# Reciprocal and ctx copies earlier in VectorE's and ScalarE's order, and twelve slots in place of ten, in a cross-attention kernel

## The chip, the cores and the metric

One core of a Trainium2 chip runs the kernel. Its engines are TensorE (PE in the profile; PEld are its weight loads), VectorE (DVE), ScalarE (ACT), GpSimd (POOL) and SyncE (SP), which here issues every DMA. The metric is the time of one execution on the device in microseconds (us), as the median of several runs.

## The reference

For each of 64 batches, 512 queries (x) attend to 77 keys that are also the values (ctx), width 512, all fp32:

```python
scores = jnp.einsum('brd,bfd->brf', H_real, H_fake)
weights = jax.nn.softmax(scores, axis=-1)
context = jnp.einsum('brf,bfd->brd', weights, H_fake)
return H_real + context
```

H_real is x (64, 512, 512), H_fake is ctx_1024 (64, 77, 512). Per batch 1.049 MB of x and 77 x 512 x 4 bytes = 0.158 MB of ctx are read, and 1.049 MB are written.

## The kernel before

The host lays x and ctx out with the width on the partitions, so that a batch's x is one tile `x_sb` of 128 partitions x 2048 (four row tiles T, four chunks C of the width). There are `UNROLL` = 10 slots of `x_sb` and `ctxT_sb`, and batch b lives in slot b mod 10 from its load to its store; the result is added in place. All other tiles are doubled by the parity of the batch, but the PSUM banks `pT_ps`, `ctx_ps` and the four `context` banks exist once.

Each engine runs its own list of steps t (`steps`, L138): three steps ahead, then a hardware loop whose body is `UNROLL` steps, then the rest. `PEEL` = 63 mod UNROLL and `ROUNDS` = 63 // UNROLL are the steps ahead and the number of rounds. No scheduler is at work: the order of each engine is the order of the code, and semaphores join the engines. What happens in step t:

- SP (L167) waits until the four chunks of batch t - 2 are added and stores it (L174). Then it waits until the store of the slot wanted next has landed (L178, which the profile counts to L153) and loads batch t + `AHEAD` (ctx L153, x L155), with AHEAD = UNROLL - 3. The first UNROLL batches are loaded ahead of step 0, so the first load within the steps is that of batch UNROLL, in step 3. The last two batches are stored by chunk (L165).
- PE (L298): `turn_ctx` (L271) transposes ctx of batch t - 1 into `ctx_ps`, after `low_ctx` of the batch before has read that bank; `score` (L261) multiplies x by ctx for batch t; `turn_probs` (L281) transposes the probabilities of t - 1 into `pT_ps`; `attend` (L294) multiplies for t - 2 into the four `context` banks, each once its add for the batch before is done.
- ScalarE (L349): `high_ctx` copies `ctx_ps` of t - 1 rounded to fp32r into two stacks (two copies, L317), `high_probs` does so with `pT_ps` (one copy), `exponentiate` (L345) takes the exponentials of the scores of t with their row sums, and `complete_probs` (L335, recorded as L317) copies `pT_ps` once more, after `low_probs1`.
- VectorE (L415): `low_ctx` and `low_probs0`/`low_probs1` (recorded as L379) compute what the rounding lost, `find_max` (L405) the row maxima of t, `invert_sum` (L413) the reciprocal of the row sums of t, and `add` (L374) adds one chunk of context t - 2 to `x_sb`.
- POOL (L223): `normalise` (L219) multiplies the exponentials of t by the reciprocals into `probs`, then `arrange_ctx` (L202 to L204) arranges ctx of t + 1 in `ctx_cols`.

The high and low parts are stacked so that fp32r matmuls give nearly fp32 results.

Of the kernel before, what the change touches and what calls it, by code (L numbers as in the profile page):

```python
# [39 lines left out]
AX = mybir.AxisListType  # L40

P = 128
UNROLL = 10
Q = 32
H = 64
AHEAD = UNROLL - 3
DMA = 16
# [3 lines left out]
class Batch:  # L51


    def __init__(self, i, offset):
        assert offset >= 0
        self.index = i * UNROLL + offset
        self.slot = offset % UNROLL
        self.parity = offset % 2
        self.round = i + offset // UNROLL
        self.offset = offset  # L60


def cross_attention(nc, xT, ctxT, outT):
    B, _, T, C, _ = xT.shape
    K = ctxT.shape[3]
    R = T * P
    Z = K - 2 * Q
    assert 0 < Z and 2 * Z <= Q and R == C * P
    assert UNROLL % 2 == 0 and 2 < AHEAD and C * R * 4 <= 4 * 2048


    PEEL = (B - 1) % UNROLL
    ROUNDS = (B - 1) // UNROLL
    assert PEEL >= 3 and ROUNDS >= 2

    with ExitStack() as stack:
# [58 lines left out]
        def tiles(bank):  # L135
            return bank[:, 0:T * K].rearrange("p (t k) -> p t k", t=T)

        def steps(engine, step, end, rounds=ROUNDS):  # L138

            for t in range(PEEL):  # L140
                step(0, t)
            with engine.Fori(0, rounds) as i:
                for u in range(UNROLL):
                    step(i, PEEL + u)
            for t in range(PEEL + rounds * UNROLL, end):
                step(0, t)
# [166 lines left out]
        @block.scalar  # L313
        def _(act):
            def copy(out, in_):

                return nc.scalar.activation(out, in_, ACT.Copy)  # L317

            def high_ctx(b):
                stack0, stack1 = ctx[b.parity]  # L320
                act.wait_ge(ctx_turned, b.index + 1)
                if b.offset >= 2:

                    act.wait_ge(context_ready, b.index * C - C)
                copy(stack0[:], ctx_ps[:])
                copy(stack1[3 * Q:P, :], ctx_ps[Q:2 * Q, :]).then_inc(ctx_high_ready, 1)

            def high_probs(b):
                act.wait_ge(probs_turned, b.index + 1)
                copy(pT[b.parity][1][:], pT_ps[:]).then_inc(probs_high_ready, 1)  # L330

            def complete_probs(b):

                act.wait_ge(probs_low_ready, b.index + 1)
                copy(pT[b.parity][0][0:K, :], pT_ps[0:K, :]).then_inc(probs_stacked, 1)  # L335

            def exponentiate(b):

                act.wait_ge(neg_max_ready, b.index + 1)
                if b.offset >= 2:  # L340

                    act.wait_ge(probs_ready, b.index - 1)
                s = b.parity
                for r in range(T):
                    last = nc.scalar.activation(exps[s][:, r, :], tiles(scores[s])[:, r, :], ACT.Exp,  # L345
                                                bias=neg_max[s][:, r:r + 1], accum_out=row_sum[s][:, r:r + 1])
                last.then_inc(exps_ready, 1)

            def step(i, t):  # L349
                if t >= 1:  # L350
                    high_ctx(Batch(i, t - 1))
                    high_probs(Batch(i, t - 1))
                exponentiate(Batch(i, t))
                if t >= 1:
                    complete_probs(Batch(i, t - 1))

            steps(act, step, end=B)
            high_ctx(Batch(0, B - 1))
            high_probs(Batch(0, B - 1))
            complete_probs(Batch(0, B - 1))  # L360

        @block.vector
        def _(dve):

            nc.vector.memset(ones[:].bitcast(F32), 1.0).then_inc(ones_ready, 1)  # L365
            for s in range(2):
                for tile in (probs[s][:, :, K + Z:3 * Q], ctx_cols[s][:, :, K + Z:3 * Q], ctx[s][1][2 * Q:3 * Q, :].bitcast(F32)):
                    nc.vector.memset(tile, 0.0).then_inc(pads_zeroed, 1)

            def add(b, c):  # L370

                dve.wait_ge(context_ready, b.index * C + c + 1)
                x = x_sb[b.slot][:, :, c, :]
                nc.vector.tensor_tensor(x, context[c][:].rearrange("p (t r) -> p t r", t=T), x,  # L374
                                        ALU.add).then_inc(chunk_added, 1)

            def low(out, value, high):

                return nc.vector.tensor_tensor(out, value, high.bitcast(F32), ALU.subtract)  # L379

            def low_ctx(b):
                stack0, stack1 = ctx[b.parity]
                if b.offset >= 2:

                    dve.wait_ge(context_ready, b.index * C - C)
                dve.wait_ge(ctx_high_ready, b.index + 1)
                low(stack1[0:K, :], ctx_ps[0:K, :], stack0[0:K, :]).then_inc(ctx_low_ready, 1)

            def low_probs0(b):
                stack0, stack1 = pT[b.parity]  # L390
                dve.wait_ge(probs_high_ready, b.index + 1)
                low(stack0[2 * Q:P, :], pT_ps[2 * Q:P, :], stack1[2 * Q:P, :]).then_inc(probs_low0_ready, 1)

            def low_probs1(b):
                stack1 = pT[b.parity][1]

                dve.wait_ge(probs_low0_ready, b.index + 1)
                low(stack1[3 * Q:P, :], pT_ps[Q:2 * Q, :], stack1[Q:2 * Q, :]).then_inc(probs_low_ready, 1)

            def find_max(b):  # L400
                dve.wait_ge(scores_ready, b.index + 1)
                if b.offset >= 2:

                    dve.wait_ge(exps_ready, b.index - 1)
                nc.vector.tensor_reduce(neg_max[b.parity][:], tiles(scores[b.parity]), AX.X, ALU.max,  # L405
                                        negate=True).then_inc(neg_max_ready, 1)

            def invert_sum(b):
                dve.wait_ge(exps_ready, b.index + 1)
                if b.offset >= 2:  # L410

                    dve.wait_ge(probs_ready, b.index - 1)
                nc.vector.reciprocal(inv_sum[b.parity][:], row_sum[b.parity][:]).then_inc(inv_sum_ready, 1)  # L413

            def step(i, t):  # L415
                if t >= 1:
                    low_ctx(Batch(i, t - 1))
                find_max(Batch(i, t))

                if t >= 2:  # L420
                    add(Batch(i, t - 2), 0)
                if t >= 1:
                    low_probs0(Batch(i, t - 1))
                if t >= 2:
                    add(Batch(i, t - 2), 1)
                if t >= 1:
                    low_probs1(Batch(i, t - 1))
                invert_sum(Batch(i, t))
                if t >= 2:
                    for c in range(2, C):  # L430
                        add(Batch(i, t - 2), c)

            steps(dve, step, end=B - 1)

            low_ctx(Batch(0, B - 2))
            find_max(Batch(0, B - 1))
            low_probs0(Batch(0, B - 2))
            low_probs1(Batch(0, B - 2))
            invert_sum(Batch(0, B - 1))
            for c in range(C):  # L440
                add(Batch(0, B - 3), c)
            low_ctx(Batch(0, B - 1))
            for c in range(2):
                add(Batch(0, B - 2), c)
            low_probs0(Batch(0, B - 1))
            low_probs1(Batch(0, B - 1))
            for c in range(2, C):
                add(Batch(0, B - 2), c)
            for c in range(C):
                add(Batch(0, B - 1), c)  # L450
# [24 lines left out]
```

## Time and profile before

| | |
|---|---|
| median of 3 runs | 385.67 us (382.24 to 388.24) |
| the profiled execution | 383.9 us |
| its span, first to last instruction | 382.1 us |
| PE busy | 343.5 us (90%) |
| DVE busy | 336.5 us (88%) |
| ACT busy | 230.0 us (60%) |
| POOL busy | 134.1 us (35%) |
| mean granted TensorE clock | 0.987 |

"Busy" is the time in which an engine executes; PE's is modelled, since matmuls are pipelined. Rows of groups give busy time, mean ns of one instruction, and the idle time before them with the engine whose work ended it. A DMA share of 1 means that all 16 DMA engines had a packet under way all the time; it can come out a little over 1. A granted clock of 1.00 is TensorE's upper level, 2.4 GHz, and 0.50 the lower, 1.2 GHz. Line numbers are those of the kernel before.

### The profile page before, as it was taken

What the parts mean: (1) busy time and instruction counts of PE and PEld (TensorE: products, weight loads), DVE (VectorE), ACT (ScalarE), POOL (GpSimd) and SP (SyncE); (2) the same over time, 40 slices, a digit from 0 to 9 for tenths busy, and PEclk for the clock granted to TensorE, in tenths of its full rate; (3) what the DMA queues carried; (4) which work ended last, traced back from release to release, by engine and by line L of the source; (5) the groups of instructions that cost most, each with busy time, mean ns of one, the idle gap of its engine ahead of it and who ended that gap; (6) DMA issues with size and microseconds to landing.
All of it is one profiled execution on the core that took longest, in us unless ns stands there. A gap on an engine that the chain in (4) does not pass through costs nothing.

```text
span 382.1 us, 14042 instructions
## 1 busy us (share of the span) xinstructions
PE 343.5 (90%) x5132; PEld 294.9 (77%) x5132; DVE 336.5 (88%) x583; ACT 230.0 (60%) x769; POOL 134.1 (35%) x390
## 2 busy tenths in 40 slices
PE   8799999999999999999999999999999999999963
PEld 6687887778778788788788787877878878878842
DVE  1499999999999999999999999999999999999993
ACT  1666666665665756756666666566575665666650
POOL 1423433433432442442343343343244244234320
PEclk9999999999999999999999999999999999999995
DMA  7999899999999999999999999999999999999998
GB/s 239 418 413 409 285 422 399 407 382 360 388 383 366 364 359 378 383 372 415 395 403 389 376 401 394 405 405 392 404 385 384 349 342 352 400 364 376 404 410 257
DMA packets 32031, 144.52 MB, mean 378 GB/s; under 512 B 3216, under 2 KB 15504, under 8 KB 16016
## 3 DMA queue, kind: packets, MB, share of 16 engines
q1 hardware_dynamic: 32016, 144.32, 99.3%
q8 instruction: 9, 0.15, 0.1%
q14 instruction: 6, 0.05, 0.0%
HBM read 77.20 MB, written 67.11 MB: 378 GB/s over the span
## 4 chain that ended last, share of the span: by engine, by line
issue 65%; POOL 24%; PE 3%; DVE 2%; DMA 2%; POOLq 1%; SPq 1%; ACT 0%; DVEq 0%
POOL probs L219 12%; POOL ctx_cols L202 6%; POOL ctx_cols L204 4%; POOL ctx_cols L203 3%; DMA x_sb<-xT 2%; PE context L294 2%; DVE pT L379 1%; DVE x_sb L374 1%; PE scores L261 1%; PE pT_ps L281 1%; POOLq L209 1%; ACT pT L317 0%; SPq L159 0%; SPq L153 0%; DVE inv_sum L413 0%
## 5 line engine op out<-in xcount | busy, mean ns | idle before, releaser
L374 DVE TENSOR_TENSOR x_sb<-context,x_sb 128x512 f32<-128x512 f32 x256 | 170.6, 688 | 5.1 <-PE context L294 1.1
L219 POOL TENSOR_TENSOR probs<-exps,inv_sum 128x308 f32<-128x308 f32 (+2 forms) x192 | 82.8, 460 | 231.3 <-DVE inv_sum L413 231.3
L317 ACT ACTIVATE pT<-pT_ps 128x512 fp32r<-128x512 f32 (+1 forms) x128 | 76.2, 595 | 133.5 <-DVE pT L379 90.1
L261 PE MATMUL scores<-ctxT_sb,x_sb 128*64 128x77 f32 x4096 | 152.3, 231 | 1.4 <-DMA x_sb<-xT 1.4
L261 PEld LDWEIGHTS scores<-ctxT_sb,x_sb 128*64 128x64 f32 x4096 | 142.3, 136 | 12.8 <-issue 12.8
L294 PE MATMUL context<-pT,ctx 128*128 128x512 f32 x512 | 135.4, 407 | 3.7 <-DVE x_sb L374 3.7
L294 PEld LDWEIGHTS context<-pT,ctx 128*128 128x128 f32 x512 | 92.3, 191 | 21.1 <-issue 4.1
L379 DVE TENSOR_TENSOR pT<-pT_ps,pT 64x512 fp32r<-64x512 f32 (+1 forms) x128 | 88.5, 691 | 4.8 <-ACT pT L317 0.7
L345 ACT ACTIVATE exps<-scores,neg_max 128x77 f32<-128x77 f32 x256 | 79.7, 325 | 7.8 <-DVE neg_max L405 7.8
L317 ACT ACTIVATE ctx<-ctx_ps 128x512 fp32r<-128x512 f32 (+1 forms) x128 | 74.9, 585 | 0.8
L281 PE MATMUL pT_ps<-identity,probs 128*128 128x128 f32 x256 | 41.9, 286 | 26.6 <-POOL probs L219 26.6
L379 DVE TENSOR_TENSOR ctx<-ctx_ps,ctx 77x512 fp32r<-77x512 f32 x64 | 44.0, 687 | 19.2 <-ACT ctx L317 19.2
L281 PEld LDWEIGHTS pT_ps<-identity,probs 128*128 128x128 f32 x256 | 26.9, 140 | 36.5 <-POOL probs L219 36.2
L345 ACT ACTIVATION_READ_ACCUMULATOR exps<-scores,neg_max 128x1 f32 x256 | 52.3, 204 | 0.0
L271 PE MATMUL ctx_ps<-identity,ctx_cols 128*128 128x128 f32 x256 | 38.4, 272 | 0.0
L271 PEld LDWEIGHTS ctx_ps<-identity,ctx_cols 128*128 128x128 f32 x256 | 31.6, 140 | 8.2
L405 DVE TENSOR_REDUCE neg_max<-scores 128x4 f32<-128x308 f32 x64 | 29.8, 465 | 7.1 <-PE scores L261 7.1
L202 POOL COPY ctx_cols<-ctxT_sb 128x308 f32<-128x308 f32 x64 | 28.5, 445 | 1.6 <-DMA ctxT_sb<-ctxT 1.6
L204 POOL COPY ctx_cols<-ctxT_sb 128x128 f32<-128x128 f32 x64 | 18.8, 294 | 0.0
L203 POOL COPY ctx_cols<-ctxT_sb 128x52 f32<-128x52 f32 x64 | 14.6, 228 | 0.0
L413 DVE RECIPROCAL inv_sum<-row_sum 128x4 f32<-128x4 f32 x64 | 11.4, 178 | 3.4 <-ACT exps L345 1.4
L244 PE MATMUL context<-ones 128*128 128x512 f32 x12 | 5.5, 642 | 1.5 <-DVE ones L365 1.5
(12 smaller groups left out, 7.8 us busy)
## 6 DMA issues: line engine op xcount, KB each, us to landing
x_sb<-xT SPq DMA_DIRECT2D x63, 1024.0 KB, 8.7
outT<-x_sb SPq DMA_DIRECT2D x62, 1024.0 KB, 10.4
ctxT_sb<-ctxT SPq DMA_DIRECT2D x64, 154.0 KB, 6.4
outT<-x_sb SPq DMA_DIRECT2D x8, 256.0 KB, 4.0
x_sb<-xT SPq DMA_DIRECT2D x4, 256.0 KB, 4.9
```

Source lines behind the costliest of these rows:

```text
L202: nc.gpsimd.tensor_copy(cols[:, :, 0:K], source[:])
L204: nc.gpsimd.tensor_copy(cols[:, :, 3 * Q:P], source[:, :, 0:Q]).then_inc(ctx_cols_ready, 1)
L219: last = nc.gpsimd.tensor_tensor(probs[b.parity][:, :, cols], source, scale.to_broadcast(list(source.shape)), ALU.mult)
L261: last = nc.tensor.matmul(tiles(scores[b.parity])[h, t, :], x_sb[b.slot][:, t, c, h], ctxT_sb[b.slot][:, c, :], start=(c == 0), stop=(c == ...
L271: last = nc.tensor.transpose(ctx_ps[:, c * P:(c + 1) * P], ctx_cols[b.parity][:, c, :], identity[:])
L281: last = nc.tensor.transpose(pT_ps[:, t * P:(t + 1) * P], probs[b.parity][:, t, :], identity[:])
L294: last = nc.tensor.matmul(context[c][:], ctx[b.parity][n][:, c * P:(c + 1) * P], pT[b.parity][n][:], start=(n == 0), stop=(n == 1))
L317: return nc.scalar.activation(out, in_, ACT.Copy)
L345: last = nc.scalar.activation(exps[s][:, r, :], tiles(scores[s])[:, r, :], ACT.Exp, bias=neg_max[s][:, r:r + 1], accum_out=row_sum[s][:, r ...
L374: nc.vector.tensor_tensor(x, context[c][:].rearrange("p (t r) -> p t r", t=T), x, ALU.add).then_inc(chunk_added, 1)
L379: return nc.vector.tensor_tensor(out, value, high.bitcast(F32), ALU.subtract)
L405: nc.vector.tensor_reduce(neg_max[b.parity][:], tiles(scores[b.parity]), AX.X, ALU.max, negate=True).then_inc(neg_max_ready, 1)
```

## The change

Three things are changed. Twelve slots stand in place of ten: with 64 batches PEEL stays 3, ROUNDS becomes 5 (of 12 steps) instead of 6 (of 10), and AHEAD 9 instead of 7; the core's memory holds twelve. On ScalarE `high_ctx` moves from the head of step t + 1 to step t, behind the exponentials and ahead of `complete_probs`. On VectorE `low_ctx` moves from the head of step t + 1 to the end of step t, between the last two adds, and the reciprocal moves ahead by one add and `low_probs1`.

```diff
-UNROLL = 10
+UNROLL = 12
...
             def step(i, t):
                 if t >= 1:
-                    high_ctx(Batch(i, t - 1))
                     high_probs(Batch(i, t - 1))
                 exponentiate(Batch(i, t))
+                high_ctx(Batch(i, t))
                 if t >= 1:
                     complete_probs(Batch(i, t - 1))
 
             steps(act, step, end=B)
-            high_ctx(Batch(0, B - 1))
             high_probs(Batch(0, B - 1))
...
             def step(i, t):
-                if t >= 1:
-                    low_ctx(Batch(i, t - 1))
                 find_max(Batch(i, t))
 
                 if t >= 2:
                     add(Batch(i, t - 2), 0)
                 if t >= 1:
                     low_probs0(Batch(i, t - 1))
+                invert_sum(Batch(i, t))
                 if t >= 2:
                     add(Batch(i, t - 2), 1)
                 if t >= 1:
                     low_probs1(Batch(i, t - 1))
-                invert_sum(Batch(i, t))
                 if t >= 2:
-                    for c in range(2, C):
-                        add(Batch(i, t - 2), c)
+                    add(Batch(i, t - 2), 2)
+                low_ctx(Batch(i, t))
+                if t >= 2:
+                    add(Batch(i, t - 2), 3)
 
             steps(dve, step, end=B - 1)
 
-            low_ctx(Batch(0, B - 2))
             find_max(Batch(0, B - 1))
```

One step of VectorE inside the loop, before, from `low_ctx` to the last two adds (the rows with REGISTER_ALU and ISA set up waits):

```order
L379 TENSOR_TENSOR ctx_1<-ctx_ps,ctx_0 77x512
L401 REGISTER_ALU
L405 TENSOR_REDUCE neg_max<-scores 128x4
L372 REGISTER_ALU
L374 TENSOR_TENSOR x_sb<-context,x_sb 128x4x128
L379 TENSOR_TENSOR pT_0<-pT_ps,pT_1 64x512
L372 REGISTER_ALU
L374 TENSOR_TENSOR x_sb<-context,x_sb 128x4x128
L379 TENSOR_TENSOR pT_1<-pT_ps,pT_1 32x512
L413 RECIPROCAL inv_sum<-row_sum 128x4
L372 REGISTER_ALU
L374 TENSOR_TENSOR x_sb<-context,x_sb 128x4x128
```

The same step of VectorE after the change, from `find_max` on (its lines are one lower there):

```order
L404 TENSOR_REDUCE neg_max<-scores 128x4
L371 REGISTER_ALU
L373 TENSOR_TENSOR x_sb<-context,x_sb 128x4x128
L378 TENSOR_TENSOR pT_0<-pT_ps,pT_1 64x512
L412 RECIPROCAL inv_sum<-row_sum 128x4
L371 REGISTER_ALU
L373 TENSOR_TENSOR x_sb<-context,x_sb 128x4x128
L378 TENSOR_TENSOR pT_1<-pT_ps,pT_1 32x512
L371 REGISTER_ALU
L373 TENSOR_TENSOR x_sb<-context,x_sb 128x4x128
L384 ISA
L378 TENSOR_TENSOR ctx_1<-ctx_ps,ctx_0 77x512
```

The reciprocal now stands behind one add and `low_probs0` instead of two adds and both low_probs, and `low_ctx` of the step's own batch stands ahead of the fourth add, which follows it.

One step of ScalarE inside the loop, before:

```order
L317 ACTIVATE ctx_0<-ctx_ps 128x512
L317 ACTIVATE ctx_1<-ctx_ps 32x512
L317 ACTIVATE pT_1<-pT_ps 128x512
L339 REGISTER_ALU
L345 ACTIVATE exps,row_sum<-scores,neg_max 128x77 x4
L317 ACTIVATE pT_0<-pT_ps 77x512
```

And after:

```order
L317 ACTIVATE pT_1<-pT_ps 128x512
L339 REGISTER_ALU
L345 ACTIVATE exps,row_sum<-scores,neg_max 128x77 x4
L324 ISA
L317 ACTIVATE ctx_0<-ctx_ps 128x512
L317 ACTIVATE ctx_1<-ctx_ps 32x512
L317 ACTIVATE pT_0<-pT_ps 77x512
```

The two copies of ctx moved from behind `complete_probs` of one step to ahead of it. On SP, at the end of its program, nine whole stores stand behind the last load where seven stood, and at its head two more pairs of loads:

```order
 L153 DMA ctxT_sb<-ctxT 128x308
 L155 DMA x_sb<-xT 128x2048
-L174 DMA outT<-x_sb 128x2048 x7
+L174 DMA outT<-x_sb 128x2048 x9
 L165 DMA outT<-x_sb 512x1x128 x8
```

PE's and POOL's orders within a step are as they were.

## Rows read from the trace of the kernel before

**Rows 1.** Stretches: us, busy us (instructions) of PE, PEld, DVE, ACT, POOL, granted clock, DMA share, GB/s.
```profile
5.00:30.00 25.00, 21.59 (x374) 18.59 (x373) 14.39 (x26) 12.86 (x46) 8.15 (x24) 1.00 1.02 407
...
35.00:45.00 10.00, 9.47 (x136) 8.22 (x138) 9.15 (x16) 5.86 (x23) 2.92 (x10) 1.00 0.80 284
45.00:175.00 130.00, 120.41 (x1840) 104.11 (x1838) 120.08 (x207) 82.11 (x277) 47.91 (x138) 1.00 1.01 384
175.00:290.00 115.00, 106.28 (x1638) 91.96 (x1635) 106.09 (x184) 73.17 (x243) 43.20 (x124) 1.00 1.01 395
290.00:350.00 60.00, 55.83 (x838) 48.20 (x839) 55.61 (x96) 37.67 (x129) 21.37 (x63) 1.00 1.00 367
...
360.00:365.00 5.00, 4.59 (x78) 4.02 (x77) 4.51 (x9) 2.94 (x9) 2.08 (x6) 1.00 1.02 426
...
375.00:380.00 5.00, 1.63 (x4) 0.72 (x3) 2.04 (x3) 0.00 (x0) 0.00 (x0) 0.50 1.03 298
```

**Rows 2.** The page: bytes moved by DMA over the span, and sizes of packets.
```profile
DMA packets 32031, 144.52 MB, mean 378 GB/s; under 512 B 3216, under 2 KB 15504, under 8 KB 16016
```

**Rows 3.** Waits of compute engines: who waited for whom, us in total, times, longest.
```profile
PE pT_ps L281 <- POOL probs L219: 26.6, 62, 1.1
DVE ctx L379 <- ACT ctx L317: 19.2, 63, 1.5
...
PE scores L261 <- DMA x_sb<-xT: 1.4, 1, 1.4
```

**Rows 4.** Waits of SP's queue, in the same form.
```profile
SPq L153 <- DMA outT<-x_sb: 221.3, 53, 7.9
SPq L174 <- DVE x_sb L374: 27.6, 7, 5.8
```

**Rows 5.** SP's issues in order of time (start, us), and x loads with median us to landing.
```profile
23.61 6.27 SPq L174 DMA_DIRECT2D outT<-x_sb  x2
38.02 0.36 SPq L153 DMA_DIRECT2D ctxT_sb<-ctxT  x1
...
95.16 0.33 SPq L155 DMA_DIRECT2D x_sb<-xT  x1
...
348.72 0.86 SPq L155 DMA_DIRECT2D x_sb<-xT  x1
349.63 19.58 SPq L174 DMA_DIRECT2D outT<-x_sb  x7
...
x_sb<-xT SPq DMA_DIRECT2D x63, 1024.0 KB, 8.7
```

**Rows 6.** Timeline: scores of batches 4 and 63, last context matmuls, last add.
```profile
26.64 2.38 PE L261 MATMUL scores<-ctxT_sb,x_sb 128*64 128x77 f32 x64
...
360.60 2.38 PE L261 MATMUL scores<-ctxT_sb,x_sb 128*64 128x77 f32 x64
...
372.88 3.75 PE L294 MATMUL context<-pT,ctx 128*128 128x512 f32 x8 [2.81 <-DVE x_sb L374]
...
376.67 0.69 DVE L374 TENSOR_TENSOR x_sb<-context,x_sb 128x512 f32<-128x512 f32 x1 [0.16 <-PE context L294]
```

**Rows 7.** Timeline of one step in mid-kernel, ScalarE and VectorE.
```profile
158.02 0.59 ACT L317 ACTIVATE pT<-pT_ps 77x512 fp32r<-77x512 f32 x1 [1.44 <-DVE pT L379]
158.23 1.29 DVE L374 TENSOR_TENSOR x_sb<-context,x_sb 128x512 f32<-128x512 f32 x2
...
158.51 1.18 ACT L317 ACTIVATE ctx<-ctx_ps 128x512 fp32r<-128x512 f32 x2
...
159.80 0.69 DVE L379 TENSOR_TENSOR ctx<-ctx_ps,ctx 77x512 fp32r<-77x512 f32 x1 [0.28 <-ACT ctx L317]
...
160.40 0.47 DVE L405 TENSOR_REDUCE neg_max<-scores 128x4 f32<-128x308 f32 x1
...
161.51 0.69 DVE L379 TENSOR_TENSOR pT<-pT_ps,pT 64x512 fp32r<-64x512 f32 x1
...
162.03 0.21 ACT L345 ACTIVATION_READ_ACCUMULATOR exps<-scores,neg_max 128x1 f32 x1
```

More of the change, by code:

```diff
@@ L67, in cross_attention @@
     Z = K - 2 * Q
-    assert 0 < Z and 2 * Z <= Q and R == C * P
+    assert 0 < Z and 2 * Z <= Q and R == C * P and C == 4
     assert UNROLL % 2 == 0 and 2 < AHEAD and C * R * 4 <= 4 * 2048
```

## The prediction, made before the changed kernel ran

> **What bounds the kernel now.** I read four views in this order: the stretches with their DMA share, the waits of the compute engines, the waits of SP's queue, and then one step of the loop in order of time.
>
> The stretches [rows 1]. The column to read is the DMA share: 1.01, 1.01 and 1.00 from 45 to 350 us. The 16 DMA engines always have a packet under way. Over the whole span they moved 144.52 MB at 378 GB/s [rows 2]. The rate differs by what is in flight. Loads alone run at 407 GB/s (5 to 30 us), stores alone at 426 (360 to 365). Loads and stores mixed run at 384, 395 and 367, which is (130 x 384 + 115 x 395 + 60 x 367) / 305 = 385 GB/s. One batch moves 1.049 MB in, 0.158 MB of context in and 1.049 MB out, 2.255 MB; at 385 GB/s that is 5.86 us.
>
> The compute engines [rows 3]. Scores waited for x once, 1.4 us. The waits that repeat are short: DVE for ScalarE's copies of ctx, 19.2 us in 63 times (0.30 each), PE for POOL's probs, 26.6 in 62 (0.43 each). The step is (360.60 - 26.64) / 59 = 5.66 us [rows 6], shorter than the 5.86 us that DMA needs. Both can be true only if a lead is being used up.
>
> SP's queue [rows 4]. It waited 221.3 us in 53 times for a store to land (the slot of the next load), and for DVE only 27.6 us in 7 times. So from the first reuse of a slot, SP is paced by transfers. Its issues [rows 5] show the lead: load 20 goes out at 95.16, and with 8.7 us to landing is there at 103.9; score 20 starts at 26.64 + 16 x 5.66 = 117.2, a lead of 13.3 us. Load 63 goes out at 348.72 and lands at 357.4; score 63 starts at 360.60: 3.2 us left. Loads go out every (348.72 - 95.16) / 43 = 5.90 us.
>
> The end. When load 63 has landed (357.4), stores 55 to 63 remain; SP issues seven of them behind that load [rows 5]. Seven at 426 GB/s are 17.2 us, and the last two batches, stored by chunk at 298 GB/s [rows 1], 7.0 us: 381.6, beside a span of 382.1. The last add begins at 376.67 [rows 6]; with the chunk's store it comes out at the same place. Thus two chains end together: the transfers, which never pause, and the compute chain, which had a lead. A change to one alone can't win much.
>
> **The change, part by part.**
>
> *Orders of DVE and ScalarE.* Now DVE's low_probs1 of the step releases ScalarE's complete_probs at 158.02, the two ctx copies follow from 158.51 to 159.69, and DVE, which has finished its adds, waits 0.28 us for them [rows 7]. That ring is the 5.66. Afterwards high_ctx stands behind the exponentials. These end at 162.24, before DVE's next low_probs1 releases anything (158.02 + 5.66 = 163.68), so 1.18 us of copies go into the 1.44 us in which ScalarE idles ahead of complete_probs. DVE finds ctx_ps ready: its wait of 0.30 goes, 5.66 - 0.30 = 5.36. The lower bound is PE's work, 5.66 - 0.43 = 5.23; the upper one is no gain, 5.66. I take 5.35, nearest to DVE's own work.
>
> The reciprocal moves ahead by one add and one low_probs1. Reduce begins at 160.40, low_probs0 at 161.51 and takes 0.69; the reciprocal could start near 162.23, and the last exponential's sum ends at 162.24 [rows 7]. It would wait about 0.05 us, at most 0.1; behind it wait add 1 and everything after. POOL gets it 1.4 us sooner, so PE's 0.43 us wait for probs is gone too. No instruction is added to DVE or ScalarE; the removal of one low_ctx ahead of the tail only balances the new one inside step 62. So the compute chain gains (5.66 - 5.35) x 60 = 19 us, if nothing else stops it.
>
> *Does the DMA follow?* A batch every 5.35 us wants 2.255 / 5.35 = 421 GB/s with loads and stores mixed, where 367 to 395 is what long stretches gave [rows 1]. It doesn't follow. The compute chain will eat its lead and then wait for x. Lead at batch 20: 13.3, plus about 5.4 because two stores fewer (2.1 MB at 385) stand ahead of the load with twelve slots, less 16 x 0.31 = 5.0, so 13.7 us; it shrinks by 5.90 - 5.35 = 0.55 a step and is gone after 25 steps, near batch 45. From there scores wait about 0.5 us a batch, and the step is DMA's 5.9. That swallows the gain in compute altogether; it comes back as a wait of some 9 or 10 us in total on x.
>
> *Twelve slots.* Slots don't limit now. A slot's way round: score 24 began at 26.64 + 20 x 5.66 = 139.84 and the last adds of that batch end at 158.23 + 1.29 = 159.52 [rows 7], 19.7 us; a store takes at most what store 0 took behind all the first loads, 38.02 - 23.61 = 14.4; the next load 8.7. That is 43 us, beside 10 x 5.9 = 59. Two more don't widen what is in flight either: SP still issues load t + ahead only once store t - 3 has landed, with one store behind it.
> The dip at 35 to 45 us (share 0.80, 2.0 us lost) stays, only later: SP has issued stores 0 and 1 from 23.61 on, and waits for store 0 till 38.02 with nothing but store 1 in flight [rows 5]. With twelve slots step 3 is still the first to load, behind the same two stores.
> What the slots do change is how much is mixed. Two batches' loads (2.41 MB) move to the opening, at 407 instead of 385 GB/s: 2.41 x (2.597 - 2.457) = 0.3 us. Two stores (2.10 MB) move behind the last load, at 426: 2.10 x (2.597 - 2.347) = 0.5 us. Bounds: nothing, if these phases slow by being longer; and with 367 for the mixed rate 0.6 + 0.8 = 1.4 us. I take 0.8.
> Cost: two more loads stand before store 0 in the queue, which is paid by the same bytes being gone later.
>
> *Tail.* Load 63 lands 5 to 6 us sooner, near 352. Compute needs 376.67 + 0.69 - 360.60 = 16.8 us from there, to 369; the stores 53 to 61 hold the queue until 352 - 2 + 9 x 2.46 = 372. So compute is no longer what ends last, and the DMA runs to the end.
>
> Sum: 383.9 (the profiled execution, span 382.1 and 1.8 around it) - 0.8 = 383.1. The median of the runs is 1.8 above that execution, so by it 384.9. I predict 384.
>
> By the Trainium skill (DMA: Bandwidth & Descriptors, Specifications) HBM gives one core about 358 GB/s; 144.52 MB would then take 404 us. The trace disagrees: 378 GB/s over the whole span [rows 2], 426 at best. The Trainium skill's figure for a core that streams alone (HBM Reference, Specifications (TRN2)) is about 425, and the stretch of stores alone agrees.
>
> **Rivals.**
>
> *A. The compute chain is the bound, and the DMA follows.* For it: 407 and 426 GB/s do occur, no score waited for x but the first, and a DMA share near 1 can come from packets that merely queue. Against it: a lead that shrinks from 13.3 to 3.2 us at a step of 5.66. Price: 19 us, less 1 for the tail that no step shortens: 383.9 - 18 = 366. A ceiling of 435 GB/s, which the Trainium skill states for the fabric (DMA: Bandwidth & Descriptors, Specifications), would allow it.
>
> *B. The mixed rate improves.* If stores are ready long before they can go, all 305 us could run as the stretch 175 to 290 did, at 395: 305 x (1 - 385 / 395) = 7.7 us, so 375. For it: nothing that the change touches; the stretches differ at the same compute step.
>
> *C. Slower: TensorE's clock falls while scores wait for x.* In the tail PE idled 2.81 us and then took 3.75 us for eight context matmuls at a granted clock of 0.5, the lower level, 1.2 GHz [rows 6, 1]. If that happens from batch 45 on, PE's 5.23 us of work doubles to 10.5, which is 4.6 us over DMA's 5.9, times 18 batches = 83 us: about 466. It decides as soon as PE's step at that clock is over 5.9 us, which is so at once. Against it: the waits are 0.5 us each, and from 5 to 30 us PE was busy only 21.59 of 25 us, with a granted clock of 1.00 all along [rows 1].
>
> *D. The new order doesn't shorten the step* (a wait of 0.3 us on the reciprocal in place of the old one). The time is the same 383 to 384, since DMA bounds it; only the views differ.
>
> **How the numbers follow.** DMA bound, 384: 0.80 (D within it, 0.15), with its own range 379 to 389 from the three runs before (382.2 to 388.2). A: 0.09. B: 0.07. C: 0.04. Two per cent, about what a measurement of this kernel tells from no change, is 378 and 393. Faster by more takes A, most of B and the lower edge of the forecast: 0.16. Slower takes C and a run of poor mixed rate (367 throughout would add 305 x (385 / 367 - 1) = 15 us): 0.06. Same: 0.78. The range 376 to 389 reaches down over B and leaves A and C out.
>
> **What would show it.** DVE's wait for ctx on ScalarE and PE's for POOL's probs near zero: the orders work. Step in the first 100 us near 5.35. Then PE waits for x in many batches from about 45 on, with a total near 10 us: the lead is gone. DMA share 1.0 from 50 us to the end, a dip still there some 5 us later; SP waiting mostly for stores. Last add near 369 and a span near 381. Wrong would be: a step of 5.35 to the end with no wait for x (A), mixed stretches above 400 GB/s (A or B), a granted clock below 1.00 before the tail (C).

## The result: slower by 3.9%, and the profile after

The changed kernel takes 400.29 us (median of 4 runs, 396.48 to 408.61), the kernel before 385.0 (382.24 to 388.24). The ratio is 1.0389, 95% interval 1.0315 to 1.0463. The forecast was 384, no change, within 376 to 389: it missed, and on the side that got 0.06. The profiled execution of the changed kernel, 408.61 us, is the slowest of its four; it is read here for what differs in kind, not for its last few us. Where a run's own times fall into a fast and a slow group, its ratio compares fast runs with fast ones.

One step of the changed kernel in mid-kernel, VectorE and ScalarE, from the timeline (start, us):

```profile
147.29 0.47 DVE L404 TENSOR_REDUCE neg_max<-scores 128x4 f32<-128x308 f32 x1
...
148.38 0.69 DVE L378 TENSOR_TENSOR pT<-pT_ps,pT 64x512 fp32r<-64x512 f32 x1
...
149.16 0.18 DVE L412 RECIPROCAL inv_sum<-row_sum 128x4 f32<-128x4 f32 x1
149.27 1.20 ACT L317 ACTIVATE ctx<-ctx_ps 128x512 fp32r<-128x512 f32 x2
...
150.81 0.59 ACT L317 ACTIVATE pT<-pT_ps 77x512 fp32r<-77x512 f32 x1 [0.34 <-DVE pT L378]
...
151.41 0.68 DVE L378 TENSOR_TENSOR ctx<-ctx_ps,ctx 77x512 fp32r<-77x512 f32 x1
...
152.61 0.47 DVE L404 TENSOR_REDUCE neg_max<-scores 128x4 f32<-128x308 f32 x1
```

Against [rows 7], from one reduce to the next 152.61 - 147.29 = 5.32 us instead of 5.66. ScalarE's idle time ahead of the last copy is 0.34 instead of 1.44, since the ctx copies fill it, and DVE starts its ctx without a wait. The compute step got what the change aims at.

The queue of instruction packets on the page, which isn't among the rows ahead of the prediction (queue, packets, MB, share), before:

```profile
q8 instruction: 9, 0.15, 0.1%
```

and after:

```profile
q8 instruction: 46, 0.75, 0.7%
```

TensorE's waits after:

```profile
PE ctx_ps L271 <- issue: 20.7, 4, 6.7
PE scores L261 <- issue: 11.1, 12, 1.8
...
PE scores L261 <- DMA x_sb<-xT: 1.6, 1, 1.6
```

and one of the four long ones in the timeline, at the jump back to the head of the loop:

```profile
82.09 2.10 PE L294 MATMUL context<-pT,ctx 128*128 128x512 f32 x8
88.96 1.11 PE L271 MATMUL ctx_ps<-identity,ctx_cols 128*128 128x128 f32 x4 [4.78 <-issue]
90.00 3.40 PE L261 MATMUL scores<-ctxT_sb,x_sb 128*64 128x77 f32 x64
```

At the jump TensorE stands still for 4.78 us, with no engine named as releaser, and then runs the scores in 3.40 us instead of 2.38. The mean granted clock around the jump is 0.87, where it was 1.00 before it:

```profile
82.50:96.00 13.50, 8.72 (x91) 7.26 (x90) 7.48 (x14) 5.41 (x21) 2.08 (x6) 0.87 1.01 376
```

Five rounds have four jumps back, and there are four such waits. With 46 instruction packets instead of 9 it looks as if TensorE's code were fetched again in every round; the runs below test that.

The stretches after, in the columns of [rows 1]:

```profile
5.00:30.00 25.00, 22.45 (x378) 19.40 (x377) 14.77 (x28) 13.82 (x47) 8.36 (x24) 1.00 1.02 410
...
100.00:150.00 50.00, 49.29 (x755) 42.72 (x755) 48.01 (x85) 35.39 (x118) 19.39 (x55) 1.00 0.98 337
150.00:200.00 50.00, 44.53 (x660) 38.70 (x658) 41.62 (x74) 30.05 (x97) 17.15 (x51) 0.93 0.99 346
```

Loads alone (5 to 30 us) move as before. Loads and stores mixed move at 337 to 358 GB/s in each stretch of 50 us from 100 to 350 us, with a DMA share of 0.98 to 1.00; over these 250 us together it is 350 GB/s, where the kernel before has 383. And SP, as in [rows 4], waits almost only for stores:

```profile
SPq L153 <- DMA outT<-x_sb: 237.3, 51, 12.9
SPq L174 <- DVE x_sb L373: 17.8, 11, 5.4
```

Two things are new, then: pauses of TensorE, and slower transfers. The runs had to say which one costs the 15 us, whether both come from the long loop, and why 0.6 MB of instructions (46 - 9 packets) would slow 144 MB of data.

### The profile page after: what moved, and what is told of

It is laid out like the page before. It is cut to its first block, busy times and chain, and to the rows that moved or that the text cites. A ratio compares the mean times of both kernels' runs of the same rounds, so it can differ in the third digit from the quotient of the medians.

```text
span 406.7 us, 14018 instructions
## 1 busy us (share of the span) xinstructions
PE 350.6 (86%) x5132; PEld 302.1 (74%) x5132; DVE 332.2 (82%) x583; ACT 237.0 (58%) x769; POOL 134.5 (33%) x390
## 4 chain that ended last, share of the span: by engine, by line
issue 28%; DMA 25%; PE 25%; POOL 9%; DVE 4%; SPq 3%; ACT 2%; POOLq 0%; DVEq 0%
DMA outT<-x_sb 22%; PE scores L261 11%; PE context L294 8%; POOL probs L219 4%; PE pT_ps L281 3%; PE ctx_ps L271 2%; POOL ctx_cols L202 2%; DMA x_sb<-xT 2%; DVE x_sb L373 2%; ACT exps L345 2%; DMA ctxT_sb<-ctxT 2%; POOL ctx_cols L204 1%; SPq L155 1%; POOL ctx_cols L203 1%; DVE pT L378 1%
## 5 line engine op out<-in xcount | busy, mean ns | idle before, releaser
L373 DVE TENSOR_TENSOR x_sb<-context,x_sb 128x512 f32<-128x512 f32 x256 | 175.0, 685 | 12.3 <-PE context L294 8.4
L261 PE MATMUL scores<-ctxT_sb,x_sb 128*64 128x77 f32 x4096 | 157.6, 235 | 12.8 <-issue 11.1
L261 PEld LDWEIGHTS scores<-ctxT_sb,x_sb 128*64 128x64 f32 x4096 | 148.0, 140 | 25.4 <-issue 25.4
L317 ACT ACTIVATE ctx<-ctx_ps 128x512 fp32r<-128x512 f32 (+1 forms) x128 | 75.8, 593 | 40.4 <-PE ctx_ps L271 35.4
L271 PE MATMUL ctx_ps<-identity,ctx_cols 128*128 128x128 f32 x256 | 40.4, 282 | 20.7 <-issue 20.7
L412 DVE RECIPROCAL inv_sum<-row_sum 128x4 f32<-128x4 f32 x64 | 11.4, 178 | 6.2 <-ACT exps L345 2.1
## 6 DMA issues: line engine op xcount, KB each, us to landing
outT<-x_sb SPq DMA_DIRECT2D x62, 1024.0 KB, 11.4
```

What stands on the lines that cost most here:

```text
L261: last = nc.tensor.matmul(tiles(scores[b.parity])[h, t, :], x_sb[b.slot][:, t, c, h], ctxT_sb[b.slot][:, c, :], start=(c == 0), stop=(c == ...
L271: last = nc.tensor.transpose(ctx_ps[:, c * P:(c + 1) * P], ctx_cols[b.parity][:, c, :], identity[:])
```

## The experiments

All are timed beside the kernel before, whose median in these sessions was 383.0 to 386.2. "Old" and "new" are the orders of VectorE and ScalarE. "Store waited for" says how many steps ago the store was that SP waits for before a load (UNROLL - AHEAD), counted in batches: in step t SP stores batch t - 2 and with a 3 waits for the store of batch t - 3, which it issued one step earlier. A 5 stands for the store of batch t - 5, issued three steps earlier. Five more runs (e5 to e8, e13) stand in the text only.

| run | slots | orders | TensorE's code | store waited for | instruction packets | median us | ratio (95%) |
|---|---|---|---|---|---|---|---|
| before | 10 | old | loop of 10 | 3 | 9 | 385.0 | 1 |
| the change | 12 | new | loop of 12 | 3 | 46 | 400.3 | 1.039 (1.032 to 1.046) |
| e1 | 10 | new | loop of 10 | 3 | 9 | 385.1 | 0.998 (0.993 to 1.004) |
| e2 | 12 | old | loop of 12 | 3 | 46 | 410.8 | 1.069 (1.062 to 1.076) |
| e3 | 10 | old | written out | 3 | 41 | 401.6 | 1.042 (1.033 to 1.051) |
| e4 | 10 | old | loop of 20 | 3 | 46 | 403.2 | 1.054 (1.047 to 1.060) |
| e14 | 12 | new | written out | 3 | 41 | 402.6 | 1.048 (1.041 to 1.055) |
| e9 | 10 | old | loop of 10 | 5 | 9 | 382.6 | 0.995 (0.991 to 1.000) |
| e10 | 10 | new | loop of 10 | 5 | 9 | 371.0 | 0.966 (0.957 to 0.976) |
| e11 | 12 | new | loop of 12 | 5 | 46 | 385.4 | 1.002 (0.997 to 1.007) |
| e12 | 10 | new | written out | 5 | 41 | 369.5 | 0.955 (0.949 to 0.961) |
| e15 | 12 | new | written out | 5 | 41 | 365.2 | 0.952 (0.948 to 0.957) |

### Which part of the change is it: orders, or the loop of twelve?

Orders alone (e1 is the changed kernel with the first line back):

```diff
-UNROLL = 12
+UNROLL = 10
```

> The two new orders with ten slots and ten steps a loop. Theory (the twelve-step loop is at fault): in the trace of the changed kernel instruction packets go on to the end (46 of them, against 9), TensorE stands still for up to 6.7 us without a releaser in four places, and loads and stores mixed move at 337 to 358 GB/s. With ten steps none of that: instruction packets end near 75 us, the mixed rate is 385 GB/s, the step 5.33 us while the lead lasts, then scores wait for x, and the time is 382 to 386 us, as before within 1%. Rival (the orders are at fault, since a faster compute chain disturbs the transfers): mixed rate 340 to 360 GB/s and 396 to 403 us.

Measured: 385.09 us, ratio 0.998, nine packets. The rival falls: the orders harm nothing. They bring nothing clear of noise either, with a step of 5.33 us while the lead lasts; from 166 us on, about batch 30, TensorE waits ahead of scores:

```profile
PE scores L261 <- issue: 17.0, 22, 1.7
```

The view names no releaser for it, but the times fit x. A load of x is issued at 193.64; with the 8.8 us to landing that are this page's median it is there at 202.4, and scores begin at 202.50 after a wait:

```profile
193.64 0.33 SPq L155 DMA_DIRECT2D x_sb<-xT  x1
```

```profile
202.50 2.38 PE L261 MATMUL scores<-ctxT_sb,x_sb 128*64 128x77 f32 x64 [1.36 <-issue]
```

It is the wait for x that the prediction placed near batch 45 for twelve slots; without its 5.4 us for the slots, its sum gives batch 35 for ten.

Slots and loop alone (e2: the kernel before with UNROLL = 12):

> Twelve slots and twelve steps a loop with the old orders. Theory (the twelve-step loop is at fault): about 45 instruction packets, four pauses of TensorE of some 5 us, and since the compute step is 5.66 us without reserve, slower than the changed kernel: 340 us of steps and 4 x 5 to 7 us of pauses give 400 to 412 us. Rival (the orders are at fault): 383 to 386 us.

Measured: 410.79 us, slower than the changed kernel as expected, with 46 packets and these pauses:

```profile
PE ctx_ps L271 <- issue: 17.1, 3, 6.4
PE ctx_ps L271 <- POOL ctx_cols L204: 4.5, 1, 4.5
```

So the twelve is at fault, and with the new orders beside it the time is 10 us lower.

### Is it TensorE's code, and is it the pauses or the packets?

e3 takes the kernel before and writes TensorE's steps out, so that each is fetched once and nothing jumps back:

```diff
-            steps(pe, step, end=B)
+            for t in range(B):
+                step(0, t)
```

> The kernel before, with TensorE's 64 steps written out and no hardware loop on that engine. It tells the traffic of instruction packets from the pauses at the end of a round: its 64 steps are fetched once each, so as many instruction packets as in the changed kernel (about 45), but no jump back. Theory 1 (it is the traffic, which lies beside the data in the same DMA engines): mixed rate falls to 340 to 360 GB/s and the time is 396 to 403 us. Theory 2 (it is the pause at the jump, where the fetch starts only when the engine has jumped): rate and time as before, 383 to 387 us, no wait of TensorE over 2 us.

Measured: 401.63 us. Its page:

```profile
q8 instruction: 41, 0.67, 0.6%
```

The stretch 100 to 350 us in the kernel before, in e1 and in e3:

```profile
100.00:350.00 250.00, 231.69 (x3545) 200.36 (x3545) 231.03 (x398) 157.35 (x528) 91.65 (x264) 1.00 1.01 383
```

```profile
100.00:350.00 250.00, 231.52 (x3526) 200.85 (x3524) 229.66 (x399) 161.22 (x533) 92.03 (x265) 1.00 1.01 383
```

```profile
100.00:350.00 250.00, 220.15 (x3358) 190.56 (x3357) 220.97 (x378) 148.65 (x503) 87.79 (x252) 1.00 1.00 359
```

In e3 the granted clock is 1.00, none of TensorE's repeated waits is longer than 2.2 us, and it is 4.2% slower than before, at 359 GB/s instead of 383. The packets go with a loss of 18 us in which no pause at a jump has a part. Theory 1 holds. (A single stretch of 50 us says less: in e3 they range from 343 to 369 GB/s, in e1 from 365 to 421.)

e4 keeps ten slots and makes TensorE's loop alone longer:

```diff
-            steps(pe, step, end=B)
+            for t in range(PEEL):
+                step(0, t)
+            with pe.Fori(0, ROUNDS // 2) as i:
+                for u in range(2 * UNROLL):
+                    step(i * 2, PEEL + u)
+            step(0, B - 1)
```

> The kernel before with ten slots, and TensorE's hardware loop alone made twenty steps long (three rounds). It isolates the length of TensorE's loop from the slots and from the other engines' loops. Theory (TensorE's loop of twelve steps is fetched again in each round): about 45 instruction packets, two pauses of 5 to 7 us at the two jumps back, 390 to 398 us. Rival (the slots or another engine's loop are at fault): 9 instruction packets and 383 to 387 us.

Measured: 403.23 us, above the expected 390 to 398. 46 packets, and two pauses for two jumps:

```profile
PE ctx_ps L271 <- issue: 11.1, 2, 5.6
```

It is TensorE's loop, not the slots and not the other engines' loops. The time is so near e3's that two pauses seem to add little to the traffic.

e14 splits the changed kernel itself: the same edit as e3, on it.

> The changed kernel with TensorE's 64 steps written out: twelve slots, new orders, SP's wait as in the change (store of three steps ago), about 41 instruction packets, no jump back on TensorE. It splits the loss of the changed kernel. Theory (SP's short wait makes the packets' traffic dear, and that alone sets the time): 395 to 402 us, as with the traffic in the kernel before (401.6), the pauses of the changed kernel being hidden behind its transfers. Rival (the pauses set the time): 380 to 388 us.

Measured: 402.57 us, just over the expected 395 to 402, ratio 1.048, beside 1.039 with the pauses. It moves 357 GB/s from 100 to 350 us. So in the changed kernel the packets' traffic sets the time, and taking the four pauses away gains nothing: transfers are late anyway, and TensorE waits for x instead. Ahead of scores it waited 11.1 us in the changed kernel, and in e14:

```profile
PE scores L261 <- issue: 31.2, 25, 2.8
```

Two runs tried to shorten the code, by computing the scores in matmuls of 128 columns instead of two times 64 (e7 with twelve slots, e8 with ten, both with the new orders):

```diff
-                        for h in (slice(0, H), slice(H, P)):
+                        for h in (slice(0, P),):
```

> The changed kernel (twelve slots, new orders), with the scores computed by matmuls that are 128 columns of x wide in place of two that are 64 wide: the same result from half the instructions, so TensorE's step has 96 instructions (weight loads and matmuls) instead of 160, and its twelve-step loop 1152, fewer than the 1600 of the ten-step loop before. It takes away the fetching but keeps slots and orders. Theory (the length of TensorE's code is the cause): about 9 instruction packets or fewer, no pause, mixed rate 385 GB/s, 381 to 386 us. Rival (twelve slots themselves slow the transfers): 9 packets, but still 395 us or more. If TensorE needs more time for the wide form, the step would be longer than 5.33 us, which the run after this one shows.

> The same wide scores with ten slots and the new orders: the control of the run before it. Theory: 382 to 387 us, as with the new orders and ten slots alone (385.1). Twelve slots beside it show what slots alone bring: 0.8 us less by the prediction's sum, nothing by the rival that slots don't matter.

Measured: 419.89 and 422.10 us. Both times miss, for TensorE becomes the bound. Its scores in e8 take 3.69 us instead of 2.38:

```profile
202.78 3.69 PE L261 MATMUL scores<-ctxT_sb,x_sb 128*128 128x77 f32 x32
```

They say nothing on what the transfers cost. What stands is that the loop of twelve short steps leaves six packets in e7, and no pause at the jumps:

```profile
q8 instruction: 6, 0.10, 0.1%
```

So a loop of twelve steps isn't fetched again by being twelve steps long; its length in instructions matters.

### Why does so little traffic cost so much?

e5 and e6 put 16 KB more per batch beside the data of the kernel before, without more instruction packets. e5 takes 17 rows of 960 bytes, e6 (16, 255) in place of (17, 240):

```diff
 sp.dma_start(ctxT_sb[b.slot][:], ctxT[b.index]).then_inc(ctx_loaded[b.slot], DMA)
+rows = xT.rearrange("b p t c q -> b p (t c q)")
+sp.dma_start(extra_sb[b.slot][:], rows[b.index, 0:17, 0:240]).then_inc(extra_loaded[b.slot], DMA)
```

> The kernel before, plus one extra load per batch of 17 rows x 960 bytes (16.3 KB, as one instruction packet) into a tile nobody reads, which adds work of about 0.9 us a batch. By its shape (17 rows don't divide over engines) it should go through one DMA engine. It measures by itself what a little traffic on one DMA engine costs. Theory (one loaded engine holds up every transfer, since SP waits until all sixteen have landed): 0.9 us more per batch on that engine, so 5.9 becomes up to 6.8 us: 395 to 430 us. Rival (only bytes count: 1 MB more in 145): 384 to 388 us.

> As the run before it, but with 16 rows x 1020 bytes, one row for each of the 16 DMA engines: the same bytes, spread evenly. Theory (uneven load is what costs): 384 to 388 us. Rival (any transfer in between, of whatever shape, disturbs the stream): as slow as the one with 17 rows, over 395 us.

Measured: e5 439.57 us, ratio 1.150 (1.139 to 1.160). That is 57 us or 0.88 us a batch, the size that the theory named, in a time above its 395 to 430. e6 406.09 us beside 383.02: here the theory misses, for the evenly spread load costs something as well. How much is less sure, as the four runs of e6 reach from 398.16 to 408.54, so 15 to 25 us.

The pages bear out the shapes: beside the kernel before, e5 has 64 more packets under 512 bytes, one a batch, and e6 has 1025 more, sixteen a batch, as if each DMA engine in use ended its part with one. They also show that e5's load isn't one packet of 16.3 KB, as an instruction packet is, but 17 of 960 bytes (1153 packets more in all, 18 a batch), so that e5 doesn't price an instruction packet.

What e5 and e6 share is that SP issues one more transfer in each batch. The timeline of SP in the kernel before shows where such a delay goes:

```profile
150.59 0.36 SPq L174 DMA_DIRECT2D outT<-x_sb  x1
155.28 0.33 SPq L153 DMA_DIRECT2D ctxT_sb<-ctxT  x1
155.80 0.34 SPq L155 DMA_DIRECT2D x_sb<-xT  x1
156.41 0.35 SPq L174 DMA_DIRECT2D outT<-x_sb  x1
161.07 0.33 SPq L153 DMA_DIRECT2D ctxT_sb<-ctxT  x1
```

The store issued at 150.59 releases the load at 161.07, in SP's next step, and a load issued at 155.28 is followed by the next store at 156.41. So from one store to the store after next it is (161.07 - 150.59) + (156.41 - 155.28) = 10.48 + 1.13 us, 5.80 us a step. This is a ring: SP waits for a store, and the next store waits for SP. Whatever makes stores land later, or SP issue longer, lengthens every step by half of it. But the sum alone doesn't tell a cause. Wherever SP waits for this store, the two parts add up to two steps, also if the store lands late because the DMA engines can't move more. In e6 SP needs 155.38 - 153.89 = 1.49 us from load to store:

```profile
153.89 0.33 SPq L155 DMA_DIRECT2D ctxT_sb<-ctxT  x1
...
155.38 0.35 SPq L178 DMA_DIRECT2D outT<-x_sb  x1
```

and the medians from issue to landing on the pages are, for the stores of e6 and of the changed kernel:

```profile
outT<-x_sb SPq DMA_DIRECT2D x62, 1024.0 KB, 10.8
```

```profile
outT<-x_sb SPq DMA_DIRECT2D x62, 1024.0 KB, 11.4
```

The ring gives (10.8 + 1.49) / 2 = 6.15 us a batch for e6 and (11.4 + 1.13) / 2 = 6.27 for the changed kernel, beside 5.80 before: over 60 batches 21 and 28 us more. The profiled executions took 22 and 25 us more than that of the kernel before, the medians 23 and 15. So the delay passes through this ring. Why stores land 0.4 and 1.0 us later in the median (10.4 on the page of the kernel before) isn't shown.

If the ring and not the DMA engines sets the pace, a wait for an older store must raise the rate. e9 (kernel before) and e10 (new orders, ten slots):

```diff
-AHEAD = UNROLL - 3
+AHEAD = UNROLL - 5
...
-            steps(sp, step, rounds=ROUNDS - 1, end=B + 2)
+            for t in range(PEEL + UNROLL):
+                step(0, t)
+            with sp.Fori(0, ROUNDS - 2) as i:
+                for u in range(UNROLL):
+                    step(i, PEEL + UNROLL + u)
+            for t in range(PEEL + (ROUNDS - 1) * UNROLL, B + 2):
+                step(0, t)
```

> The kernel before with AHEAD = 5 in place of 7, so that SP waits for the store of five steps ago instead of three: up to two more stores in flight. It asks whether the mixed rate of 385 GB/s (against 407 for loads alone) is what the 16 DMA engines can do, or what SP's waits allow. Theory (transfers wait for the slowest of 16 engines, and a deeper queue lets the others go on): mixed rate over 395 GB/s and, with the compute step of 5.66 us as the next bound, 378 to 382 us. Rival (reading and writing mixed costs that much anyway): 383 to 386 us.

> Ten slots, the new orders and AHEAD = 5. Theory (a deeper queue lifts the mixed rate): now the compute step of 5.33 us isn't in the way, so the gain shows in full, 360 to 376 us. Rival (the mixed rate is fixed): 382 to 386 us.

Measured: e9 382.58 us, ratio 0.995 (0.991 to 1.000), between the ranges of theory and rival; e10 370.97 us, ratio 0.966 (0.957 to 0.976), as the theory had it. The stretches 50 to 200 us of e9:

```profile
50.00:200.00 150.00, 139.03 (x2125) 120.05 (x2120) 138.41 (x240) 95.22 (x316) 56.43 (x162) 1.00 1.01 396
```

and of e10:

```profile
50.00:200.00 150.00, 147.02 (x2246) 127.50 (x2245) 144.01 (x255) 104.56 (x337) 58.57 (x168) 1.00 1.02 419
```

396 GB/s is one batch in 5.7 us, the old compute step; 419 is one in 5.4, the new one. Loads and stores mixed can go at 419 GB/s. SP now waits for DVE and for no store, as the list of its waits in e10 shows:

```profile
SPq L174 <- DVE x_sb L379: 216.6, 62, 6.0
```

The new orders alone brought 0.2%, which is nothing clear of noise, the longer wait alone 0.5%, both together 3.4%. That answers what the arithmetic couldn't: the DMA engines could move more than 385 GB/s all along, and SP's wait kept them from it. "Longer wait" stands for the 5 in the table and not for more data in flight as such: on the page of e9 a store lands after 7.4 us and a load of x after 9.5, beside 10.4 and 8.7 before, and in e10 after 12.4 and 14.3.

And the packets, with the longer wait (e12 is e10 with TensorE's steps written out, e11 the changed kernel with AHEAD = 7):

> Ten slots, new orders, AHEAD = 5, and TensorE's 64 steps written out: about 41 instruction packets, no jump. With AHEAD = 7 and the old orders that traffic cost 18 us. Theory (room in flight absorbs it): 370 to 376 us, as without the packets (371.0). Rival (the packets hold up one DMA engine): 385 us or more.

> The changed kernel (twelve slots, new orders, instruction packets to the end) with SP waiting for the store of five steps ago instead of three (AHEAD = 7). Theory (instruction packets cost so much because SP's wait for the store of three steps ago leaves transfers no room, and any delay of one of them is passed on): with the room the traffic is absorbed, the rate is over 390 GB/s while TensorE runs; what stays are the four pauses at the jumps, part of which the slots' lead covers: 372 to 384 us. Rival (one DMA engine is held up by the packets, whatever is in flight): 394 us or more.

Measured: e12 369.54 us with 41 packets, just under the expected range, beside 371.0 with nine. The traffic costs nothing here; with the short wait it cost 18 us in e3, and e14, with the new orders and twelve slots, is 17 us above e1 with ten. e11 385.39 us, just over the expected 372 to 384, at 402 and 389 GB/s in 50 to 200 and 200 to 350 us. Here the pauses show:

```profile
PE ctx_ps L277 <- issue: 9.1, 2, 5.1
PE ctx_ps L277 <- POOL ctx_cols L210: 7.2, 2, 3.7
```

L277 is `turn_ctx` there, at the head of the loop. These are four waits again, 16.3 us in all; two are put down to POOL, which arranges ctx for it. e15 is e11 with TensorE's steps written out:

> Twelve slots, new orders, TensorE's steps written out, and SP waiting for the store of five steps ago. Against the same with twelve slots and TensorE's loop (385.4) it shows the price of the pauses alone; against ten slots (369.5) what two more slots bring. Theory (pauses cost what is left, slots nothing): 368 to 373 us. Rival (twelve slots harm by themselves): 378 us or more.

Measured: 365.19 us, under the expected 368 to 373, ratio 0.952 (0.948 to 0.957), the fastest of all. By the ratios (1.002 and 0.952) the pauses cost 5% or 19 us, some five per jump, once late transfers don't hide them; and twelve slots are no harm. Against e12 they give 4 us by the medians and 1 us by the ratios (0.952 beside 0.955), whose intervals overlap, so a gain from slots isn't shown.

```profile
50.00:200.00 150.00, 147.26 (x2245) 127.65 (x2244) 144.04 (x255) 104.58 (x338) 58.27 (x168) 1.00 1.02 420
```

Last, the longer wait under the load on one engine (e13: e5 with AHEAD = 5):

> The kernel before with the extra 17-row load per batch and SP waiting for the store of five steps ago. With the wait of three steps it cost 56 us. Theory (the short wait passes every delay on, a longer one absorbs it): 383 to 395 us. Rival (the 17-row load fills one DMA engine, which then is the bound whatever is in flight): 425 us or more.

Measured: 497.97 us, ratio 1.299 (1.293 to 1.306), above the rival's 425 us. The longer wait makes this load dearer: 114 us instead of 57. The stretch 200 to 350 us has a DMA share of 0.86, so part of the DMA engines have no packet under way part of the time:

```profile
200.00:350.00 150.00, 109.69 (x1514) 96.58 (x1515) 99.81 (x168) 65.19 (x223) 39.60 (x114) 0.92 0.86 281
```

That would fit one engine with more work than the others, for which all transfers wait, but no view tells the engines apart. Nor is it shown which engine carries the instruction packets, and why e13 is slower than e5.

## Why the prediction was wrong, point by point

**The orders and the step.** Right: 5.32 us against 5.35, ctx waited for in 6 steps instead of 63 (21.0 us in all, up to 6.4 at once), POOL's probs neither, and the reciprocal 0.78 us behind low_probs0 where 0.72 is the bare distance, a wait of 0.06 against the 0.05 given.

**"The 16 DMA engines always have a packet under way ... one batch takes 5.86 us" and "It doesn't follow".** This is one of the two steps that failed. A DMA share of 1.01 was read as the DMA engines' limit, and 385 GB/s as what they can move when loads and stores mix. e10 has a share of 1.02 at 419 GB/s, so the share doesn't tell whether more could be moved. What held the rate down was SP's wait for the store of batch t - 3. That SP waited 221.3 us for stores [rows 4] was seen and put down to bandwidth; those rows fit both readings, and e9 and e10 decide. For the time of the orders alone the wrong bound gave the right number (e1: 385.1). That is luck of a kind: the 5.86 us a batch had been read from the kernel in which that wait sets the pace, and the new orders leave the wait as it is. Rival A priced a compute-bound kernel at 366; e10 and e15 are that kernel, at 371 and 365, but only with SP's wait moved.

**"Two more don't widen what is in flight either".** Right for twelve slots with AHEAD = 9: SP waits for the same store as before. With that wait the packets cost 17 and 18 us (e14 beside e1, e3), with the longer one nothing (e12).

**"What the slots do change is how much is mixed", "I take 0.8".** This is the step whose failure made the kernel slower. The sum had a gain of 0.8 us for the slots, and as cost only two loads ahead of store 0, called paid. That twelve slots also make TensorE's loop twelve steps long was put at nothing, without a reason. A step is 160 weight loads and matmuls, so the loop grew from 1600 to 1920 of them plus waits, and from fetched once to fetched each round. With SP's short wait that traffic costs 18 us on the kernel before (e3), and the changed kernel is as slow without its pauses (e14), so it makes up the loss of 15 us. In place of -0.8 us the term measured +15 (+27 with the old orders, e2). The Trainium skill (Runtime: NRT & Kernel Launch, Instruction fetch mechanics) says that TensorE's instruction memory holds 2048 instructions and is refilled in blocks of 16 KiB, that code is fetched in sequence, and that a jump to code outside a window of two blocks stalls until that is fetched. The packets agree: 0.75 MB in 46, 16.3 KB each; so do the stalls of about 5 us at the jumps of the long loop. The window of two blocks doesn't fit the loop of ten steps, which is longer than that and jumps back with 9 packets in all and no such stall. By an estimate from the packets of e12 and that section's figure of 2048, 41 packets for 64 steps make 6.4 blocks for ten steps and 7.7 for twelve, of eight; so the loop of twelve just failed to be held, and at which length between the two that begins isn't shown. The section also calls the cost of streaming mostly hidden; here e12 agrees and e3, at 18 us, doesn't.

**Rival C, the clock.** It fell, though not while scores waited for x, but after the pauses: 0.93 in 150 to 200 us, and 1.0 us more for the scores behind the jump shown above. In e1 TensorE waited 17.0 us in 22 times for scores, and its clock stayed at 1.00 from 50 to 350 us, so waits for x of up to 1.7 us didn't lower it.

**The dip after the first loads.** Right in time and too large in size: the first load that waits for a store left SP at 43.35 us instead of 38.02, but the DMA share fell only to 0.94 and 0.92 (40 to 45 and 45 to 50 us), where 0.80 had been before.

## What to carry to other kernels

A DMA share of 1 with an issuing queue that waits for landings is not yet a bandwidth bound. Such a queue's time to landing and own issuing add up to the steps they span whatever the cause, so the rows can't decide; let the queue wait for an older transfer and look at the rate, before buying slots. And a longer loop body is a change to each engine's code: count its instructions, and look at the instruction packets on the page before and after.

## What the runs showed of the hardware that was not expected

- TensorE's loop of 1600 weight loads and matmuls left 9 instruction packets in all, one of 1920 left 46. The pause at each jump of the long one is some 5 us, with a granted clock of 0.87 around the one shown.
- 41 instruction packets, 0.67 MB, in place of 9 cost 18 us where SP waits for the store of batch t - 3 (e3) and nothing where it waits for that of t - 5 (e12).
- Loads and stores mixed moved at 420 GB/s over 150 us (e15).
- A load of 17 x 960 bytes more per batch cost 57 us in 383 (e5), and 114 us with the longer wait (e13: 498.0 beside 383.6); 16 x 1020 bytes cost 15 to 25 us (e6).
- The same scores took 3.69 us in 128-column matmuls and 2.38 us in pairs of 64 columns (e8).
